# Column copies by tile, routing logits one stage earlier, and the loads around the first gathers of an expert stage

## The edit

It has six parts. (1) `Transpose` works tile by tile: each tile's two transposes go to one of four banks in turn, and ScalarE alone copies 256 columns per tile; VectorE's copies are gone. (2) The routing logits of an expert stage are computed in the stage in front, each tile's two tiles behind its transposes, into bank 4. (3) The index product has bf16 operands; the token's number is split into tile and row so that each is exact, and VectorE puts them together again. (4) The loads of slot 1's weights, and what follows them, wait until GpSimd has issued the first two gathers. (5) ScalarE takes the exponential of the routing gap and a dummy Gelu ahead of its other work in the stage. (6) In slot attention, the first context squares come after the first queries and logits.

```diff
 class Transpose:
-    def tensor(self, pe):
-        for half in range(2):
-            for t in range(4 * half, 4 * half + 4):
-                pe.wait_ge(self.src_ready, t + 1)
-                for c in range(C):
-                    last = self.nc.tensor.transpose(
-                        self.k.ps[:, self.bank0 + 2 * c + half, (t % 4) * P:(t % 4 + 1) * P],
-                        self.src[:, t, c * P:(c + 1) * P], self.k.ident)
+    def bank(self, t):
+        return self.k.ps[:, self.bank0 + t % 4, 0:C * P]
+
+    def tensor(self, pe, behind=None):
+        for t in range(NT):
+            pe.wait_ge(self.src_ready, t + 1)
+            if t >= 4:
+                pe.wait_ge(self.ready, t - 3)
+            for c in range(C):
+                last = self.nc.tensor.transpose(self.bank(t)[:, c * P:(c + 1) * P], self.src[:, t, c * P:(c + 1) * P],
+                                                self.k.ident)
             last.then_inc(self.done, 1)
+            if behind and t >= 2:
+                behind(t - 2)
+        if behind:
+            behind(NT - 2)
+            behind(NT - 1)
-    def vector(self, dve):
...
     def scalar(self, act):
-        for half in range(2):
-            act.wait_ge(self.done, half + 1)
-            self.nc.scalar.copy(self.dst[:, 0, half * 512:half * 512 + 512],
-                                self.k.ps[:, self.bank0 + half, :]).then_inc(self.ready, 1)
+        for t in range(NT):
+            act.wait_ge(self.done, t + 1)
+            self.nc.scalar.copy(self.dst[:, :, t * P:(t + 1) * P], self.bank(t).rearrange("p (c n) -> p c n", c=C)
+                                ).then_inc(self.ready, 1)
 class Residual:
-        self.zT.vector(dve)
...
+    def tensor(self, pe, route=None):
+        if route is None:
+            self.zT.tensor(pe)
+            return
...
+        def logits(t):
+            pe.wait_ge(self.zT.ready, t + 1)
+            for c in range(C):
+                last = nc.tensor.matmul(k.ps[:, LOGITS, t * E:(t + 1) * E], k.zT[:, c, t * P:(t + 1) * P], w_route[:, c, :],
+                                        start=c == 0, stop=c == C - 1)
+            last.then_inc(k.logits_done[route], 1)
+        self.zT.tensor(pe, logits)
 # local and causal attention
-                residual.tensor(pe)
+                residual.tensor(pe, "e1" if name == "la" else "e2")
 # slot attention, ScalarE
-                context_squares(0, 0, range(FULL + 1))
                 turned(0, 0)
                 square(0, 0, 0)
                 queries_out(0, 0)
                 logits_out(0, 0)
+                context_squares(0, 0, range(FULL + 1))
                 exponentials(0, 0)
 # experts
-        spread = sb("spread", [P, 2 * NT, 2, SLOTS])
-        lanes = sb("lanes", [P, 2 * NT, SLOT])
+        spread = sb("spread", [P, 2 * NT, 3, SLOTS], BF16)
+        lanes = sb("lanes", [P, 2 * NT, SLOT], BF16)
 # SyncE
-                for par in range(2):
-                    load_in(par, par)
-                    load_out(par, par)
+                load_in(0, 0)
+                load_out(0, 0)
+                sp.wait_ge(gathers_begun, 1)
+                load_in(1, 1)
+                load_out(1, 1)
 # GpSimd
                 gather(0, 0)
                 gather(1, 1)
+                pool.sem_inc(gathers_begun, 1)
 # TensorE
-                for t in range(NT):
-                    dst = ps[:, 4, t * E:(t + 1) * E]
-                    for c in range(C):
-                        last = nc.tensor.matmul(dst, k.zT[:, c, t * P:(t + 1) * P], w_route[:, c, :],
-                                                start=c == 0, stop=c == C - 1)
-                last.then_inc(logits_done, 1)
...
-                        last = nc.tensor.matmul(ps[:, 5, 0:(1 + way) * SLOTS], lanes[:, i, :],
-                                                spread[:, i, 0:1 + way, :].rearrange("p a s -> p (a s)"),
+                        last = nc.tensor.matmul(ps[:, 5, 0:(2 + way) * SLOTS], lanes[:, i, :],
+                                                spread[:, i, 0:2 + way, :].rearrange("p a s -> p (a s)"),
 # ScalarE
-                if not gated:
-                    fold.scalar(act, FOLD_BANKS)
...
-                rows_out(0)
                 act.wait_ge(gap_ready, 1)
                 nc.scalar.activation(share2[:, :], gap[:, :], ACT.Exp).then_inc(exp_ready, 1)
+                nc.scalar.activation(unused[:, :], k.const("minus_half")[:, 0:1], ACT.Gelu)
+                if not gated:
+                    fold.scalar(act, FOLD_BANKS)
+                rows_out(0)
 # VectorE
-                nc.vector.tensor_copy(gather_at[:, :], token).then_inc(gather_known, 1)
+                order.after(nc.vector.tensor_copy(token[:, :], row))
+                nc.vector.scalar_tensor_tensor(out=gather_at[:, :], in0=tile, scalar=float(P), in1=token[:, :],
+                                               op0=ALU.mult, op1=ALU.add).then_inc(gather_known, 1)
```

More of the change, by code:

```diff
@@ L35 @@
                ("prefer", 8), ("slot_floor", SLOTS_EACH), ("slot", SLOTS), ("window_count", 1),
-               ("slot_from", SLOTS + 1), ("row_in_slot", SLOT), ("token", B * S // P), ("spare", SLOTS), ("earlier_expert", 64), ("last_key", 3 * TB)]:
+               ("slot_from", SLOTS + 1), ("row_in_slot", SLOT), ("tile_of", B * S // P), ("row_from_one", 1), ("spare", SLOTS), ("earlier_expert", 64), ("last_key", 3 * TB)]:
     CONST_COLS[_n] = (_at, _at + _w)
@@ L67 @@
 PARTS = 3
+LOGITS = 4
 class Core:
@@ L110, in build @@
         k.y_rows = nc.dram_tensor("y_rows", [2 * B * S + SLOTS * SLOT, D], F32)
+        k.logits_done = {n: k.sem(n + "_logits_done") for n in ("e1", "e2")}
         k.second_loaded = {n: k.sem(n + "_second_ahead") for n in ("e1", "e2")}
@@ L239, in __init__ @@
         self.ready = k.sem(name + "_columns_ready")
-    def tensor(self, pe):
-        for half in range(2):
-            for t in range(4 * half, 4 * half + 4):
-                pe.wait_ge(self.src_ready, t + 1)
-                for c in range(C):
-                    last = self.nc.tensor.transpose(
-                        self.k.ps[:, self.bank0 + 2 * c + half, (t % 4) * P:(t % 4 + 1) * P],
-                        self.src[:, t, c * P:(c + 1) * P], self.k.ident)
-            last.then_inc(self.done, 1)
-    def vector(self, dve):
-        for half in range(2):
-            dve.wait_ge(self.done, half + 1)
-            self.nc.vector.tensor_copy(self.dst[:, 1, half * 512:half * 512 + 512],
-                                       self.k.ps[:, self.bank0 + 2 + half, :]).then_inc(self.ready, 1)
+    def bank(self, t):
[8 more added lines that the diff above has]
+                                                self.k.ident)
+            last.then_inc(self.done, 1)
+            if behind and t >= 2:
[3 more added lines that the diff above has]
+            behind(NT - 1)
     def scalar(self, act):
-        for half in range(2):
-            act.wait_ge(self.done, half + 1)
-            self.nc.scalar.copy(self.dst[:, 0, half * 512:half * 512 + 512],
-                                self.k.ps[:, self.bank0 + half, :]).then_inc(self.ready, 1)
+        for t in range(NT):
+            act.wait_ge(self.done, t + 1)
+            self.nc.scalar.copy(self.dst[:, :, t * P:(t + 1) * P], self.bank(t).rearrange("p (c n) -> p c n", c=C)
+                                ).then_inc(self.ready, 1)
 class Norm:
@@ L339, in gpsimd @@
             self.rstd(pool, t)
-    def tensor(self, pe):
-        self.zT.tensor(pe)
+    def tensor(self, pe, route=None):
+        if route is None:
+            self.zT.tensor(pe)
+            return
+        nc, k = self.nc, self.k
+        w_route = k.route[route][0]
+        pe.wait_ge(k.loaded[route], 16 * 2)
+        def logits(t):
[5 more added lines that the diff above has]
+        self.zT.tensor(pe, logits)
     def scalar(self, act):
@@ L507, in _ @@
                 last.then_inc(lastv_done, 1)
-                pe.wait_ge(zT.ready, 4)
+                pe.wait_ge(zT.ready, NT)
                 for m in range(C):
@@ L667, in _ @@
                 norm.vector(dve, order)
-                zT.vector(dve)
                 dve.wait_ge(weights_loaded, 16 * NWEIGHTS)
+                dve.wait_ge(zT.src_ready, NT)
                 nc.vector.tensor_tensor(k.x[:, :, :], k.x[:, :, :], bo[:, :].unsqueeze(1).broadcast_to([P, NT, D]), ALU.add)
@@ L854, in _ @@
                     rT.tensor(pe)
-                    pe.wait_ge(rT.ready, 4)
+                    pe.wait_ge(rT.ready, NT)
                 pe.wait_ge(weights_loaded, 16 * 5)
@@ L1007, in _ @@
                                                     ).then_inc(rT.src_ready, 1)
-                    rT.vector(dve)
                 dve.wait_ge(weights_loaded, 16 * 5)
@@ L1573, in _ @@
                 residual.normalise(dve, NT - 1)
-                residual.zT.vector(dve)
 def causal_attention(nc, k):
@@ L1620, in experts @@
         from_slot = sb("from_slot", [P, 2 * NT, SLOTS + 1])
```

(53 more changed lines are left out.)

## The computation

```python
x = x + xattn0(layernorm(x), ctx)      # 16 heads, 257 keys per batch entry
x = x + local_attn(layernorm(x))       # windows of 4, stride 2
x = x + moe0(layernorm(x))             # 8 experts, 2 per token, gelu, layernorm
x = x + slot_attn(layernorm(x), ctx)   # 3 rounds, softmax over slots, GRU
x = x + causal_attn(layernorm(x))      # rotary, 16 heads
x = x + moe1(layernorm(x))             # 8 experts, 2 per token, gelu * sigmoid, layernorm

# routing, the part that matters here (moe0)
logits = einsum('btd,de->bte', x, Wg) + bg
top2_vals, top2_idx = top_k(logits, 2)
scores = softmax(top2_vals)
```

## The kernel as it stood

| | before |
|---|---|
| time, median of 3 | 1463.31 us |
| profiled execution: time, span | 1463.72 us, 1461.9 us |
| TensorE busy | 1235.3 us, 84% of the span |
| VectorE busy | 671.3 us, 46% |
| ScalarE busy | 546.1 us, 37% |
| GpSimd busy | 386.5 us, 26% |
| mean granted TensorE clock | 0.922 of full speed |
| bytes moved by DMA | 159.06 MB, 109 GB/s |

### Profiler output for the unedited kernel

How to read it: one execution, slowest core, us unless ns; L and a number is a source line. 1 busy time by engine, 2 the same in 40 slices (tenths; PEclk the granted TensorE clock), 3 DMA queues, 4 the chain that set the end, 5 groups by cost and what they waited for, 6 DMA issues and landing times. The chain is left out here.

```text
span 1461.9 us, 26283 instructions
## 1 busy us (share of the span) xinstructions
PE 1235.3 (84%) x7816; PEld 962.8 (66%) x7817; DVE 671.3 (46%) x1852; ACT 546.1 (37%) x1581; POOL 386.5 (26%) x507
## 2 busy tenths in 40 slices
PE   5999999877678799991599999996998499999993
PEld 3777777646676699990244444443587488889893
DVE  3555555546874300006245454556375333334343
ACT  2555555512231344440334353532242044444441
POOL 3121211134521222224211111120373123333331
PEclk9999999978788899995599999998899589999997
DMA  6211111033001566652823030300000457888774
GB/s 209 59 43 52 45 50 48 22 120 111 0 0 37 178 199 200 199 165 61 268 79 116 0 115 1 114 1 1 0 1 1 132 167 241 234 230 229 255 241 128
DMA packets 105073, 159.06 MB, mean 109 GB/s; under 512 B 20376, under 2 KB 81722, under 8 KB 105024
## 3 DMA queue, kind: packets, MB, share of 16 engines
q1 hardware_dynamic: 100608, 146.39, 33.0%
q0 software_dynamic: 4416, 12.06, 2.4%
HBM read 149.20 MB, written 9.18 MB: 108 GB/s over the span
## 5 line engine op out<-in xcount | busy, mean ns | idle before, releaser
L1879 PE MATMUL ps<-e_xT,e_win 128*128 128x128 f32 x2208 | 260.3, 279 | 12.4 <-DMA e_bin<-in_L_ffn_bg_dram 7.2
L1879 PEld LDWEIGHTS ps<-e_xT,e_win 128*128 128x128 f32 x2208 | 256.9, 195 | 20.7 <-issue 19.2
L1890 PE MATMUL ps<-w_second,e_hT 128*128 x736 | 166.5, 379 | 0.0
L1890 PEld LDWEIGHTS ps<-w_second,e_hT 128*128 128x128 f32 x736 | 136.3, 190 | 16.6
L2064 DVE SCALAR_TENSOR_TENSOR e_hT<-e_tanh,e_gelu 128x128 f32<-128x128 f32 x184 | 58.5, 318 | 164.5 <-ACT e_tanh L1923 162.9
L1920 ACT ACTIVATE e_gelu<-ps,e_bin 128x128 f32<-128x128 f32 x184 | 67.6, 367 | 140.1 <-PE ps L1879 131.4
L1926 ACT ACTIVATE e_hT<-ps,e_bin 128x128 f32<-128x128 f32 x184 | 67.5, 367 | 90.9 <-PE ps L1879 78.4
L639 ACT ACTIVATE ca_probs<-ca_masked,ca_nbias 128x257 f32<-128x257 f32 x128 | 63.5, 498 | 70.7 <-DVE ca_nbias L714 70.7
L1764 POOL DMA_INDIRECT y_rows<-e_y,e_scatter_at x46 | 48.7, 1060 | 129.2 <-DVE e_y L2088 121.0
L2088 DVE TENSOR_TENSOR e_y<-ps,e_bout 128x256 f32<-128x256 f32 x23 | 9.8, 425 | 150.1 <-PE ps L1890 150.1
L710 DVE CUSTOM_DVE_ANT_0 ca_masked<-ps,ca_hide 128x257 f32<-128x257 f32 x128 | 49.4, 424 | 41.7 <-PE ps L545 41.7
(11 more groups left out here) (293 smaller groups left out, 2390.8 us busy)
## 6 DMA issues: line engine op xcount, KB each, us to landing
e_win<-in_L_ffn_W_dram SPq DMA_DIRECT2D x23, 1024.0 KB
e_win<-in_L_ffn_Wi_dram SPq DMA_DIRECT2D x23, 1024.0 KB, 8.5
e_win<-in_L_ffn_Wg_dram SPq DMA_DIRECT2D x23, 1024.0 KB, 9.5
ca_ctxT<-in_ctxT_dram SPq DMA_DIRECT2D x32, 257.0 KB, 2.8
sa_ctxT<-in_ctxT_dram SPq DMA_DIRECT2D x16, 514.0 KB, 4.1
w_second<-in_L_ffn_W_dram SPq DMA_DIRECT2D x8, 1024.0 KB, 12.4
sa_rows<-in_ctx_dram SPq DMA_DIRECT2D x32, 256.0 KB
w_second<-in_L_ffn_Wo_dram SPq DMA_DIRECT2D x8, 1024.0 KB, 12.6
```

Of the source, the lines that this page charges most:

```text
L1879: last = nc.tensor.matmul(ps[:, HB + n % 4, i * SLOT:(i + 1) * SLOT], w[:, par, c, n * P:(n + 1) * P], xT[:, c, :], start=c == 0, stop=c = ...
L1890: last = nc.tensor.matmul(ps[:, YB, 0:D], hT[:, par, n, :], k.w_second[:, one, n, :].rearrange("p e d -> p (e d)"), start=n == 0, stop=n = ...
```

## Timing with the edit

Faster: a run takes 1.6% less time than it did.

The changed kernel takes 1438.18 us (median of 4 runs, 1437.05 to 1438.35) against 1463.43 us for the kernel before, run beside it: a ratio of 0.9839, 95% interval 0.9821 to 0.9857, about 25 us less. The prediction was 1438 us.

A forecast was written before the change was run, and what follows sets the result against it. No engine is full where expert stages begin; a serial chain of logits, choice, indices and gather bounds them. Stage gains of 11.3 and 13.2 us plus smaller parts make 27, less 2 for collisions: 1438 us, range 1428 to 1449.

The forecast's parts named there:

- first routing stretch: Start of the first expert stage: logits 6.4, index product 1.6 less 0.3, gather 3.6; sum 11.3 us (second stage 13.2).
- smaller parts: Outside the main chain: early Gelu table about 1 us, shorter column copies about 1, later squares 0 to 3.
- collisions: Whole kernel: 2 us taken off the 27 us that the terms gave together.
- Logits into the stage in front: Both expert stage starts: logits run between transposes, only the last tile's about 0.6 us remain; 6.4 us gained each.
- column copies: Over all stage ends: the shorter last column copies give about 1 us.
- Index product in bf16: Expert stage starts: half the records, second half waits for lanes; 1.6 and about 4.2 us less, 0.3 given back each.
- Gather from about 8 to 4.5 us by holding slot 1's loads: First gather with slot 1's weights held: 8.1 to 4.5 us in the first expert stage, 7.4 to about 4.5 in the second.
- Slot 0's weights as the next bound: Second expert stage: weights land 8.5 us after issue, about when the rows come, so little more is to be had.
- later squares: The later squares were to give 0 to 3 us.
- Gelu table: Second expert stage: Gelu's table loaded early gives about 1 us.
- The strongest way to the other side: ScalarE's copies and interleaved logits lengthen stage ends, slot 1's late weights stall the second slot: 1468 us; chance of slower 0.04.

## Review

### Why the prediction was right, and where two of its terms were not

The main cause, shown by undoing it: about 20 of the 25 us come from the serial chains at the start of the two expert stages, from the output projection of the attention stage in front to the first expert product, 96.3 us in all before and 76.1 after. With the routing logits put back behind the barrier, these two stretches grow by 10.9 us together; with the index product in float32, by 5.6; without the hold on slot 1's loads, by 4.8. The sum is about 21, against 20.2 measured. With all three undone the stretches are back at 95.6 us and the kernel at 0.9973 of its time before.

The prediction's time was right to the microsecond; its sum was less so. It gave the first routing stretch 11.3 us and the second 13.2; the smaller parts got about 2.5, less 2 for collisions, so 0.5 outside the stretches. Measured are 12.05, 8.2 and, outside, 5.2.

*Logits into the stage in front, 6.4 us each.* The mechanism was right: only the last tiles' logits remain behind the transposes. Measured are 6.0 us in the first stage and 4.7 in the second. Most of the difference between the two is TensorE's clock. The view of windows, for the changed kernel, the end of the first of the two stage ends and then two windows of the second (start, end and length; busy time and count of TensorE, its weight loads, VectorE, ScalarE and GpSimd; then the granted clock):

```profile
453.00:457.00 4.00, 3.27 (x26) 3.04 (x24) 0.78 (x2) 1.12 (x3) 0.71 (x2) 0.80 0.00 0
1113.00:1117.00 4.00, 3.44 (x24) 2.90 (x23) 4.00 (x17) 1.39 (x4) 3.35 (x8) 1.00 0.00 0
1117.00:1123.00 6.00, 5.60 (x32) 5.50 (x30) 1.02 (x3) 1.49 (x4) 1.41 (x3) 0.55 0.00 0
```

In the second stage end the clock was granted at 2.4 GHz up to about 1117 us and then mostly at 1.2 (0.55 of full speed on average), while TensorE was busy throughout, and the last 12 records took 2.57 us instead of 1.79. In the kernel without the hold on slot 1's loads, which has the same code in this stage end, they took 1.40 us, and VectorE took up the logits 14.8 us after the projection instead of 16.7. A small part of the 6.0 and 4.7 us belongs to the column copies: with the logits back behind the barrier, the first of them starts 13.64 and 13.91 us after the projection, against 13.97 and 14.25 before.

*Index product in bf16, 1.3 and 3.9 us.* Right: from the logits' first use to the first gather it is 1.4 and 4.5 us shorter. It goes from 32 records to 16, and its second half still waits for the lanes, as forecast. The forecast took 4.2 us off the product in the second stage, more than the 3.5 us that half of its 32 records at 0.22 us make; it fell by more still, from 7.06 to 2.09 us, as the records became shorter too, 0.06 to 0.08 us each.

*Gather from about 8 to 4.5 us by holding slot 1's loads.* This step failed in the second stage. In the first, the gather fell from 8.1 to 3.4 us, 4.7 gained where 3.6 were forecast. In the second it rose from 7.4 to 8.4 us. The prediction took slot 1's loads to be what stands in its way. But with these held until the rows had landed it still took 7.3 us, and with slot 0's loads held as well, 3.8: slot 0's loads are what it waits on. In the first of these two runs no packet of the gathers moved for the 5.5 us after the issue, until slot 0's 2 MB of weights and then, for 3 us more, the small loads behind them had nearly all passed. The faster indices made this worse, by bringing the gather closer to those loads: it was issued 9.3 us after slot 0's before, and 4.8 us after; with the index product back in float32, 9.9 us after them, it took 6.2 us. How the 7.4 us of the kernel before divide between slot 0's loads and slot 1's, no run shows. In the first stage slot 0 is 1 MB with one such small load, and the gather, 4.6 us behind it, took 3.4 us, hardly more than the 3.2 with no weights under way. The hold was still worth having in the second stage, 8.4 us against 10.5 without it. The Trainium skill, "DMA: Bandwidth & Descriptors", section "Queues, rings and completion order", says that each DMA engine takes turns between the queues that have work for it. The trace agrees where slot 1's loads are concerned: in the kernel before, 94 packets of the gathers and 314 of SyncE's loads moved between 1169 and 1171.8 us. It does not where slot 0's are: with slot 1's loads held until the rows had landed, none of the gathers moved beside 870 of SyncE's between 1141.5 and 1147 us, while with no loads under way the first moved 1.8 us after the issue. Whether the gather had anything ready for the engines in that time, the trace does not show.

*Slot 0's weights as the next bound, landing with the rows.* They did not become it: in both stages the first expert product is released by ScalarE's copy of the rows, 477.09 and 1148.49 us. Only with slot 0's loads held back, too, did it wait for them.

*Smaller parts, 2 to 5 us, less 2 for collisions.* The later squares give little. At the end of the first expert stage the changed kernel is 14.4 us ahead of the one before; its first queries of slot attention come 25.2 us earlier, but of these further 10.8 us all but 0.8 are gone by the next queries: the squares still wait for the same rows, and now stand between the two. The timeline of ScalarE shows it; before:

```profile
710.67 0.42 ACT L1401 ACTIVATE sa_squares<-sa_rows 128x256 f32<-128x256 f32 x1 [11.86 <-DMA sa_rows<-in_ctx_dram]
...
716.91 0.37 ACT L1416 ACTIVATE sa_qT<-ps,slot_w_in 128x128 f32<-128x128 f32 x1 [1.76 <-PE ps L1287]
...
729.54 0.37 ACT L1416 ACTIVATE sa_qT<-ps,slot_w_in 128x128 f32<-128x128 f32 x1 [1.12 <-PE ps L1287]
```

and after:

```profile
691.70 0.37 ACT L1431 ACTIVATE sa_qT<-ps,slot_w_in 128x128 f32<-128x128 f32 x1 [1.76 <-PE ps L1302]
...
696.05 0.42 ACT L1416 ACTIVATE sa_squares<-sa_rows 128x256 f32<-128x256 f32 x1 [0.71 <-DMA sa_rows<-in_ctx_dram]
...
714.32 0.37 ACT L1431 ACTIVATE sa_qT<-ps,slot_w_in 128x128 f32<-128x128 f32 x1 [3.10 <-PE ps L1302]
```

The column copies show 0.3 us at each of the two stage ends in front of the expert stages, and nothing by the value projection of local attention (330.51 us against 330.54). The Gelu table shows no steady gain: the first slot's products of the second expert stage took 10.16 us before and 8.93 to 10.30 us in the seven traces that load it early. What made up for the lost 5 us was not forecast: 3.2 us inside local attention, on work that the change does not edit and whose cause stays open.

That the total came out to the microsecond is luck: two misses, 5.0 us too much in the second stretch and 4.7 too little outside the stretches, stood against each other. The strongest way to the other side, stage ends stretched by ScalarE's copies and by interleaved logits, did not come about: the logits' first use comes earlier in both stages.

### What to carry to other kernels

Where a stage begins with a long chain of small steps, cut the chain by moving a step to where its inputs arrive one by one, and check the gain at the first big operation behind it, not at the step itself. Before you hold back a load for the sake of a transfer that others wait for, ask which loads are under way when that transfer will now be issued, those issued ahead of it and the small ones included: a faster chain moves it into other company. A total that comes out right does not show that its terms are: undo the parts one by one.

### What was not expected of the hardware

One VectorE operation, a multiplication of two 128 x 1024 operands in local attention, takes 1.22 us or 2.87 us. Five of its eight instances were slow before and three after, with the same code and data; the first that differs starts within 0.02 us of the same time. The timeline there, beside GpSimd, before and after:

```profile
356.63 1.89 POOL L840 TENSOR_TENSOR la_Vblk<-la_V,consts 128x1024 f32<-128x1024 f32 x1 [10.84 <-PE ps L917]
356.73 2.87 DVE L1046 TENSOR_TENSOR la_weight<-la_weight,la_rinv 128x1024 f32<-128x1024 f32 x1
...
356.70 2.98 POOL L856 TENSOR_TENSOR la_Vblk<-la_V,consts 128x1024 f32<-128x1024 f32 x1 [10.94 <-PE ps L933]
356.71 1.23 DVE L1061 TENSOR_TENSOR la_weight<-la_weight,la_rinv 128x1024 f32<-128x1024 f32 x1
```

Before, GpSimd's product started 0.10 us ahead, and VectorE's was the slow one; after, the two started within 0.01 us of each other, and GpSimd's took 2.98 us instead of 1.89. All eight slow instances of the two traces start 0.10 to 0.13 us behind a GpSimd product, and the fast ones but this one start while GpSimd has none running. The Trainium skill, "SBUF — State Buffer", section "Who interferes with whom", says that a VectorE instruction with two inputs in SBUF and a GpSimd instruction that reads SBUF shut each other out. The trace agrees: in both pairs one of the two takes over 1 us longer.

From the value projection of local attention to its output projection the trace of before shows 115.1 us, and the seven traces with the changed column copies show 111.9 to 112.9. But two of the six experiments had five slow instances as well and still took 112.4 and 112.9 us, at a granted TensorE clock of 0.87 and 0.85 from 340 to 442 us where before had 0.82; so this does not settle what the 3.2 us are made of, and that stays open. There is only one trace of the kernel before.
